# The two ends of a depth stream: last block's norm moved into the first turns, first x added back and stored block by block

## Chip, cores and metric

One core of one Trainium2 chip. The metric is the time on the device of one execution, in microseconds, as the median of several runs. TensorE (PE), VectorE (DVE), ScalarE (ACT) and GpSimd (POOL) each run their own list of instructions in order; SyncE (SP) issues the DMAs. They wait for each other through semaphores.

## The reference

The input x has 4 sequences of 512 tokens with 128 features. It goes through four pairs of a cross attention and a feed-forward part, each on the layer norm of x and each added to x. The last feed-forward part is itself a model with six layers. With `n = layernorm(x)`:

```
y = n
for i in range(6):
    y = attn_layer(shift_tokens(y), ...) + y      # 16 heads of 64, window of 32, rotary q and k with l2 norm
    y = ffn_layer(shift_tokens(y), ...) + y       # layer norm, W1, a * gelu(gate), W2
x = x + y
```

`shift_tokens` moves the second half of the features one token on. So the first x must be kept until the sixth layer is done, and each of the four sequences is independent of the others all the way.

## The kernel before

x lies in on-chip memory with features on the partitions and 4 blocks of 512 tokens (one block is one sequence) along the columns. The cross attentions and the earlier feed-forward parts run as stages. The last one, called the depth stream here, is one long software pipeline over 96 tiles of 128 tokens: 6 layers x 4 blocks x 4 tiles.

**The order.** The list `slots` (lines 975 to 987) holds entries `(kind, lag, k)`. In turn number T every engine walks this list and does, of each kind, its own share for tile T + lag; so one turn holds the qk products of tile T, the scores of tile T - 2, the softmax, values and output of tile T - 3, the output product and residual add of tile T - 4. Kinds that begin with f (the feed-forward layer) are done once for four tiles, for the block whose first tile is T + lag (`due`, line 991): `fxf` copies x shifted, `fin` transposes it, `fstat` and `fapp` take and apply the norm, `fback` transposes back, `fg` makes the two expert products and the gelu, `fstt` their product on VectorE, `fdown` the last product, `fres` (line 1315) adds it to x. Each engine works through its share strictly in this order.

**Norm of a block.** Five helpers do one layer norm (lines 226 to 266): TensorE transposes the block (`ln_pe_in`), VectorE takes statistics (`ln_stats`), GpSimd the power -1/2 (`ln_pool`), VectorE applies it (`ln_apply`), TensorE transposes back (`ln_pe_back`), ScalarE copies the result out of PSUM.

**The start of the stream.** The input norm of the stream (the norms of x that become y) is done inside the last cross attention, stage 3. `follow[3]` (line 284) says in which of its turns the norm of each block starts: block 0 in turn 10, 1 in turn 12, 2 in turn 16, 3 in turn 20. Block 3 gets its last residual add in turn 19, so its norm stands after all other work of the stage. ScalarE's kind `mx` (line 507) writes the normed block over x after its save has landed: SP copies each block to memory (`x_saved`, line 1432) as soon as its residual add is done. Each engine starts the stream when its share of stage 3 is over; ScalarE first loads the table set for logarithm and exp (line 1471). The stream's first instructions are the shift of tile 0 on ScalarE (kind `shift`, line 1170), which waits for block 0 only, and the product `qk` (line 1048). The scores of tile 0 (`sim`, turn 2) wait for all four normed blocks, as they use the PSUM banks of the norm.

**A turn's chain.** Per tile there are four rounds k of: `qk` on TensorE, `sq` on ScalarE (line 1187), the reduction `n2` (line 1241) and two rotation products `uw` on VectorE (lines 1266, 1270), `ad` on GpSimd. Round k + 2 waits for the `uw` of round k. Then `clamp` (line 1244) on VectorE, `rs` (logarithm and exp) on ScalarE (line 1190), `newton` (line 1247) on VectorE, `mul` on GpSimd, and the transposes `tr` on TensorE in the next turn.

**The end.** After the last turn SP waits for the last `fres`, loads the whole saved x (1 MB, line 1437) into the free room, VectorE adds it to x (line 1494) in one instruction over 2048 columns, and SP stores x to the output (line 1439).

Of the kernel before, what the change touches and what calls it, by code (L numbers as in the profile page):

```python
# [18 lines left out]
ACT = mybir.ActivationFunctionType  # L19
ALU = mybir.AluOpType  # L20
# [30 lines left out]
def program(nc, A, out, x_dram, cw_dram):  # L51
    ctx = ExitStack()
    with ctx:
# [227 lines left out]
                       ("pt", -2, 1), ("lb", "at", l), ("mb", "from", 1), ("mt", "from", 5), ("add", -4, 0),  # L281
                       ("q", n // 2, 0), ("sum", 0, 0), ("xn", "at", l), ("mx", "from", 1), ("mc", "from", 5)])

        follow = [{}, {}, {12: 0, 20: 1, 28: 2, 36: 3}, {10: 0, 12: 1, 16: 2, 20: 3}]

        def xwork(i):

# [21 lines left out]
        for i in range(4):  # L309
            if i < 2:  # L310
                ln_no.update({(2 * NB * i + NB + b): 2 * NB * i + NB + b for b in range(NB)})
            base = 2 * NB * i
            for kind, u, k in xwork(i):
                if kind in ("li", "mi"):
                    ln_no[2 * NB * i + NB * (kind == "mi") + u] = base
                    base += 1

        xring = {}
        for i in range(4):
# [615 lines left out]
        def rwkv_dve(dve, stage):  # L935
# [37 lines left out]
        TL = NB * NT  # L973
        SEQ = 4
        slots = [
# [7 lines left out]
            ("ot", -3, 0), ("shift", 1, 0), ("fres", -9, 0), ("sim", -2, 0), ("ad", 0, 2),  # L983
            ("qk", 0, 3), ("sq", 0, 3), ("ot", -3, 1), ("sim", -2, 1), ("fg", -8, 2), ("tr", -1, 2), ("n2", 0, 3),
            ("mul", -1, 3),
# [5 lines left out]
        def due(turn, kind, lag):  # L991

            tile = turn + lag
            if kind[0] == "f" and tile % SEQ:
                return None
            return tile

# [40 lines left out]
        def stream_pe(pe, L, J, kind, k):  # L1038
# [77 lines left out]
            elif kind == "ot":  # L1116
                pe.wait_ge(s["lot"], SLACK + T + 1)
                pe.wait_ge(s["ring_ev"], SLACK + ring_no(L, ("ot", J, k)) - 1)
                bank = ring_bank(("ot", J, k))
                for c in range(4):  # L1120
                    cc = 4 * k + c
                    mm = pe.transpose(bank[:, c * TT:(c + 1) * TT], lotok[:, 128 * cc:128 * cc + 128], ident)  # L1122
                mm.then_inc(s["ring_mm"], 1)
            elif kind == "wo":
                if first:
                    pe.wait_ge(d["lo"], 16 * lay + 16)
                pe.wait_ge(s["ring_ev"], SLACK + ring_no(L, ("ot", J, 1)) + 1)
                pe.wait_ge(s["lblk"], SLACK + T)
                pe.wait_ge(s["fh"], SLACK + L * 3 * NB + wo_at[J])
                carry_wait(pe)  # L1130
                for c in range(8):
                    mm = pe.matmul(ps[7][:, 0:TT], wlo[:, c * 128:(c + 1) * 128], oT[:, c, :],  # L1132
                                   start=(c == 0), stop=(c == 7))
                mm.then_inc(s["ly"], 1)
            elif kind == "fin":
                pe.wait_ge(s["xs_ffn"], SLACK + I + 1)
                pe.wait_ge(s["fblk"], SLACK + I)
                pe.wait_ge(s["xn"], SLACK + DEEP + I)
                ln_pe_in(pe, DEEP + I, xf, 6)
            elif kind == "fback":  # L1140
                ln_pe_back(pe, DEEP + I, 6)
            elif kind == "fg":
                w = DCH[k]
                if first and k == 0:
                    pe.wait_ge(d["ffn"], 48 * lay + 48)
                pe.wait_ge(s["xn"], SLACK + DEEP + I + 1)
                if k:
                    pe.wait_ge(s["gelu"], SLACK + 3 * I + k)
                carry_wait(pe)
                pe.matmul(ps[6][0:w, :], w1[:, DI + 128 * k:DI + 128 * k + w], xnT,  # L1150
                          start=True, stop=True).then_inc(s["f_mm"], 1)
                pe.wait_ge(s["fh"], SLACK + 3 * I + k)
                pe.wait_ge(s["lblk"], SLACK + L * TL + val_at[(J, k)])
                pe.matmul(ps[7][0:w, :], w1[:, 128 * k:128 * k + w], xnT,  # L1154
                          start=True, stop=True).then_inc(s["f_mm"], 1)
            elif kind == "fdown":
                pe.wait_ge(s["gelu"], SLACK + 3 * I + 3)
                pe.wait_ge(s["fh"], SLACK + 3 * I + 3)
                carry_wait(pe)
                for kk in range(3):  # L1160
                    w = DCH[kk]
                    mm = pe.matmul(ps[6][:, :], w2[0:w, kk * D:(kk + 1) * D], fhid[0:w, kk, :],  # L1162
                                   start=(kk == 0), stop=(kk == 2))
                mm.then_inc(s["fy"], 1)

        def stream_act(act, L, J, kind, k):
# [17 lines left out]
            elif kind == "sq":  # L1184
                act.wait_ge(s["qk_mm"], SLACK + n + 1)
                act.wait_ge(s["n2"], SLACK + n - 1)
                act.activation(sq[k % 2], ps[k % 2][:, :], ACT.Square).then_inc(s["sq"], 1)  # L1187
            elif kind == "rs":
                act.wait_ge(s["n2c"], SLACK + T + 1)
                act.activation(lnn[:, p, :], n2[:, p, :], ACT.Ln).then_inc(s["lnn"], 1)  # L1190
# [44 lines left out]
        def stream_dve(dve, L, J, kind, k):  # L1235
            T, t, lay = L * TL + J, J % NT, reads_layer(L, J)
            I, b = L * NB + J // NT, J % TL // NT
            n, p = 4 * T + k, J % 2
            if kind == "n2":
                dve.wait_ge(s["sq"], SLACK + n + 1)  # L1240
                dve.tensor_reduce(n2[:, p, 8 * k:8 * k + 8], heads(sq[k % 2]), AX.X, ALU.add).then_inc(s["n2"], 1)  # L1241
            elif kind == "clamp":
# [62 lines left out]
            elif kind == "fstt":  # L1305
                w = DCH[k]
                if J % TL == 0 and k == 0:
# [4 lines left out]
                carry_wait(dve)  # L1312
                dve.scalar_tensor_tensor(fhid[0:w, k, :], ps[7][0:w, :], lvec[0:w, 3 + k:4 + k],
                                         fgel[0:w, k % 2, :], ALU.add, ALU.mult).then_inc(s["fh"], 1)
            elif kind == "fres":
                dve.wait_ge(s["fy"], SLACK + I + 1)
                dve.scalar_tensor_tensor(x[:, b * BT:(b + 1) * BT], ps[6][:, :], lvec[:, 2:3],
                                         x[:, b * BT:(b + 1) * BT], ALU.add, ALU.add).then_inc(s["fblk"], 1)

        def stream_pool(pool, L, J, kind, k):  # L1320
# [1 line left out]
            I = L * NB + J // NT  # L1322
            n, p = 4 * T + k, J % 2
            u = uu[:, 4 * p + k, :]
            if kind == "ad":
                pool.wait_ge(s["uw"], SLACK + n + 1)
                pool.tensor_tensor(u, u, ww[:, k, :], ALU.add).then_inc(s["ad"], 1)  # L1327
            elif kind == "mul":
# [7 lines left out]
        def stream_sp(sp, L, J, kind, k):  # L1336
# [24 lines left out]
            elif kind == "wo" and last:  # L1361
                sp.wait_ge(s["ly"], SLACK + T + 1)
                carry_wait(sp)
                sp.dma_start(wlo, A["Wlo"][:, bass.ds((lay + 1) * LH * LD, LH * LD)]).then_inc(d["lo"], 16)
            elif kind == "fres" and J % TL == TL - NT and J < DEPTH * TL - NT:
                sp.wait_ge(s["fblk"], SLACK + I + 1)
                carry_wait(sp)
                sp.dma_start(w1, A["W1"][:, bass.ds((lay + 1) * 2 * DI, 2 * DI)]).then_inc(d["ffn"], 16)
# [35 lines left out]
        def _(sp):  # L1404
# [28 lines left out]
            for b in range(NB):  # L1433
                sp.wait_ge(d[f"save{b}"], 16)
            stream(sp, stream_sp)
            sp.wait_ge(s["fblk"], SLACK + NB * DEPTH)
            sp.dma_start(room[:, 0:TOK], x_dram).then_inc(d["save"], 16)
            sp.wait_ge(s["total"], SLACK + 1)
            sp.dma_start(out, x[:, :]).then_inc(d["out"], 16)
            sp.wait_ge(d["out"], 16)  # L1440

        @block.gpsimd
        def _(pool):
# [31 lines left out]
        def _(dve):  # L1475
# [13 lines left out]
            xattn_dve(dve, 3, X3)  # L1489
            dve.memset(xf[64:128, 0:1], 0.0).then_inc(s["xf0"], 1)  # L1490
            stream(dve, stream_dve)
            dve.wait_ge(d["save"], 16)
            dve.wait_ge(s["fblk"], SLACK + NB * DEPTH)
            dve.tensor_tensor(x[:, :], room[:, 0:TOK], x[:, :], ALU.add).then_inc(s["total"], 1)

        @block.tensor
        def _(pe):
# [123 lines left out]
```

## Time and profile before

| | |
|---|---|
| timed runs (3) | 3245.43, 3245.56, 3249.16 us; median 3245.56 |
| profiled execution | 3254.4 us, span of its instructions 3252.8 us |
| mean granted TensorE clock | 0.973 |
| busy | PE 2997.3 us (92%), DVE 2018.0 (62%), ACT 1569.8 (48%), POOL 1475.9 (45%) |
| depth stream | about 1408 to 3241 us of the span |

The times of single instructions come from the profiled execution alone; its span begins at 0. In a timeline each row gives the start, the length, the engine, the line, the operation, what it writes and reads, how often, and in square brackets how long the engine stood idle before it and what ended that. A clock of 1.00 is 2.4 GHz, 0.50 is 1.2 GHz.

### The profile page before, as it was taken

How to read it: one execution, taken by the hardware profiler on the slowest of the kernel's cores; microseconds unless marked ns; L12 is line 12 of the kernel's file. 1: busy time of each engine (PE TensorE's matmuls, PEld its weight loads, DVE VectorE, ACT ScalarE, POOL GpSimd, SP SyncE). 2: the span in 40 equal slices, each digit the busy share in tenths (PEclk: the TensorE clock that was granted, in tenths of full speed). 3: DMA queues.
4: the chain of work that ended last, by engine and by line, in shares of the span. 5: the costliest groups of instructions: out<-in, count | busy, mean ns of one | idle time of the engine just before them, and what ended most of it. 6: DMA issues, size and time to landing. Idle time of an engine off the chain costs nothing. (4 is left out here: it accounts for less than half of the span.)

```text
span 3252.8 us, 86973 instructions
## 1 busy us (share of the span) xinstructions
PE 2997.3 (92%) x35892; PEld 1692.2 (52%) x35892; DVE 2018.0 (62%) x3837; ACT 1569.8 (48%) x2839; POOL 1475.9 (45%) x1249
## 2 busy tenths in 40 slices
PE   6889987799999999879999999999999999999996
PEld 3544444454444444535555555555555555555554
DVE  6742244465222222668777777788777777877783
ACT  2522234455222222456666556666666656655663
POOL 5724421122444444345545445545554454454451
PEclk9989998899999999899999999999999999999997
DMA  2023300001544443011111111211111111111110
GB/s 82 1 79 120 120 21 1 1 9 36 154 119 121 122 123 92 7 27 35 34 49 35 38 32 48 48 29 43 46 35 35 48 35 42 28 49 47 28 35 27
DMA packets 66102, 169.11 MB, mean 52 GB/s; under 512 B 14385, under 2 KB 34002, under 8 KB 56882
## 3 DMA queue, kind: packets, MB, share of 16 engines
q1 hardware_dynamic: 65714, 163.56, 19.6%
q8 instruction: 289, 4.73, 0.6%
q14 instruction: 99, 0.81, 0.1%
HBM read 110.49 MB, written 2.69 MB: 35 GB/s over the span
## 5 line engine op out<-in xcount | busy, mean ns | idle before, releaser
L1327 POOL TENSOR_TENSOR arena<-arena 128x512 f32<-128x512 f32 x384 | 487.5, 1270 | 763.6 <-DVE arena L1270 763.4
L1215 ACT ACTIVATE arena<-ps 128x512 f32<-128x512 f32 x960 | 561.3, 595 | 317.7 <-PE ps L1055 152.1
L841 POOL TENSOR_TENSOR arena<-arena 128x512 f32<-128x512 f32 x280 | 353.6, 1263 | 408.2 <-PE ps L799 274.2
L824 DVE TENSOR_TENSOR arena<-ps,arena 128x512 f32<-128x512 f32 x280 | 193.8, 692 | 535.1 <-PE ps L793 529.1
L1048 PE MATMUL ps<-arena 128*128 128x512 f32 x768 | 408.5, 614 | 30.7 <-issue 29.4
L814 ACT ACTIVATE arena<-ps 128x512 f32<-128x512 f32 x280 | 167.2, 597 | 551.5 <-PE ps L791 551.5
L1331 POOL TENSOR_TENSOR arena<-arena,rs 128x512 f32<-128x512 f32 x384 | 400.2, 1042 | 59.3 <-DVE rs L1254 59.3
L1241 DVE TENSOR_REDUCE n<-arena 128x8 f32<-128x512 f32 x384 | 256.1, 667 | 175.8 <-ACT arena L1187 175.5
L1187 ACT ACTIVATE arena<-ps 128x512 f32<-128x512 f32 x384 | 228.8, 596 | 223.6 <-PE ps L1048 223.0
L799 PE MATMUL ps<-arena 128*128 128x512 f32 x560 | 286.0, 593 | 5.0 <-POOL arena L841 5.0
L791 PE MATMUL ps<-arena 128*128 128x512 f32 x560 | 286.0, 592 | 0.0
L793 PE MATMUL ps<-arena 128*128 128x512 f32 x560 | 286.0, 592 | 0.0
L1055 PE MATMUL ps<-cst,arena 128*128 128x128 f32 x1536 | 245.5, 282 | 19.0 <-POOL arena L1331 16.7
L1270 DVE TENSOR_TENSOR arena<-ps,arena 128x512 f32<-128x512 f32 x384 | 261.5, 681 | 0.0
L1266 DVE TENSOR_TENSOR arena<-ps,arena 128x512 f32<-128x512 f32 x384 | 260.9, 680 | 0.0
L1055 PEld LDWEIGHTS ps<-cst,arena 128*128 128x128 f32 x1536 | 169.6, 140 | 165.2 <-POOL arena L1331 76.0
L1132 PEld LDWEIGHTS ps<-arena 128*128 128x128 f32 x1536 | 180.3, 193 | 77.1 <-issue 77.0
L1064 PE MATMUL ps<-arena 128*64 128x512 f32 x768 | 207.8, 619 | 5.0 <-DMA arena<-in_Wqkv 2.9
L228 POOL TENSOR_TENSOR rstd<-var,neghalf 128x4 f32<-128x4 f32 x56 | 57.9, 1034 | 334.8 <-DVE var L252 334.8
L1132 PE MATMUL ps<-arena 128*128 128x128 f32 x1536 | 198.5, 283 | 1.7 <-ACT arena L1215 0.8
L1292 DVE TENSOR_TENSOR arena<-ps,lrc 128x1024 f32<-128x1024 f32 x96 | 117.6, 1225 | 131.3 <-PE ps L1111 127.4
L1111 PEld LDWEIGHTS ps<-arena 64*32 64x32 f32 x12288 | 134.8, 106 | 103.6 <-issue 103.3
(195 smaller groups left out, 4681.0 us busy)
## 6 DMA issues: line engine op xcount, KB each, us to landing
arena<-arena SPq DMA_DIRECT2D x384, 128.0 KB, 2.6
arena<-cw_M SPq DMA_DIRECT2D x35, 768.0 KB, 5.9
arena<-cw_M SPq DMA_DIRECT2D x34, 512.0 KB, 5.7
arena<-cw_M SPq DMA_DIRECT2D x14, 1024.0 KB, 5.3
arena<-cw_M SPq DMA_DIRECT2D x43, 256.0 KB, 4.6
arena<-in_Wqkv SPq DMA_DIRECT2D x36, 256.0 KB, 3.0
arena<-in_M2gu SPq DMA_DIRECT2D x48, 128.0 KB, 2.1
arena<-in_M2dn SPq DMA_DIRECT2D x48, 64.0 KB, 2.0
```

Source lines behind the costliest of these rows:

```text
L791: pe.matmul(ps[4 + st % 2][:, :], wgu[:, r, 0:128], xna[:, j * BT:(j + 1) * BT], start=True, stop=True).then_inc(s["gu_mm"], 1)
L793: pe.matmul(ps[6 + st % 2][:, :], wgu[:, r, 128:256], xna[:, j * BT:(j + 1) * BT], start=True, stop=True).then_inc(s["gu_mm"], 1)
L799: pe.matmul(ps[j][:, :], wdn[:, r, :], hid[:, v % 3, :], start=False, stop=False, skip_group_check=True).then_inc(s["dn_mm"], 1)
L841: pool.tensor_tensor(hid[:, st % 3, :], gup[:, st % 2, :], cwb[m][r][:, j * BT:(j + 1) * BT], ALU.mult).then_inc(s["hid"], 1)
L1048: pe.matmul(ps[k % 2][:, :], xs[:, at:at + TT], wqkv[:, k * HALF:(k + 1) * HALF], start=True, stop=True).then_inc(s["qk_mm"], 1)
L1055: mm = pe.transpose(bank[:, c * TT:(c + 1) * TT], uu[:, 4 * (J % 2) + k, c * 128:(c + 1) * 128], ident)
L1132: mm = pe.matmul(ps[7][:, 0:TT], wlo[:, c * 128:(c + 1) * 128], oT[:, c, :], start=(c == 0), stop=(c == 7))
L1215: act.activation(dst, src, ACT.Copy).then_inc(s["ring_ev"], 1)
L1266: dve.tensor_tensor(heads(u), heads(ps[k % 2][:, :]), cos.to_broadcast([128, 8, LD]), ALU.mult)
L1270: dve.tensor_tensor(halves(w), halves(ps[k % 2][:, :])[:, :, ::-1, :], sin.rearrange("p l (a e) -> p l a e", a=2).to_broadcast([128, 8, 2, ...
L1327: pool.tensor_tensor(u, u, ww[:, k, :], ALU.add).then_inc(s["ad"], 1)
L1331: pool.tensor_tensor(heads(u), heads(u), rs[:, p, 8 * k:8 * k + 8].unsqueeze(2) .to_broadcast([128, 8, LD]), ALU.mult).then_inc(s["rope"], 1)
```

## The change

**At the start.** Block 3 is taken out of `follow[3]`, so stage 3 does no norm for it. The stream gets two kinds: `yi` with lag 0 and `yb` with lag -1, due for tile 0 alone, that is in turns 0 and 1. `yi` comes behind the first `qk` of its turn: TensorE waits for block 3's residual add and transposes the block into bank 4, VectorE takes the statistics, GpSimd the power. `yb` comes behind the first `qk` of turn 1: VectorE applies the norm, TensorE transposes back, ScalarE waits for the save and copies the block over x. In the lists of VectorE and ScalarE `yi` and `yb` stand ahead of everything that they do of `rs`, `newton` and `n2` in that turn.

**At the end.** In the last layer, for each block b: SP, at `fxf`, loads block b of the saved x into 512 columns of `qks` (the scales of q and k, used up by then), after the add of the block before. A new kind `fsum` (lag -8, between the second `fstt` and `fstat`) adds it on VectorE to x, after ScalarE has read x for the feed-forward layer. `fres` then adds the layer's output as before, and SP stores block b to the output. After the last turn SP waits only for the four stores.

```diff
-        follow = [{}, {}, {12: 0, 20: 1, 28: 2, 36: 3}, {10: 0, 12: 1, 16: 2, 20: 3}]
+        follow = [{}, {}, {12: 0, 20: 1, 28: 2, 36: 3}, {10: 0, 12: 1, 16: 2}]
...
+        ln_no[NB * Y + NB - 1] = DEEP - 1
...
         slots = [
-            ("exp", -3, 0), ("qk", 0, 0), ("rs", -1, 0), ("tr", -2, 3), ("sq", 0, 0), ("newton", -1, 0), ("mul", -1, 0),
+            ("exp", -3, 0), ("qk", 0, 0), ("yi", 0, 0), ("yb", -1, 0), ("rs", -1, 0), ("tr", -2, 3), ("sq", 0, 0),
+            ("newton", -1, 0), ("mul", -1, 0),
...
-            ("tr", -1, 1), ("mul", -1, 2), ("fg", -8, 1), ("uw", 0, 2), ("fstt", -8, 1), ("fstat", -7, 0),
+            ("tr", -1, 1), ("mul", -1, 2), ("fg", -8, 1), ("uw", 0, 2), ("fstt", -8, 1), ("fsum", -8, 0), ("fstat", -7, 0),
...
-            if kind[0] == "f" and tile % SEQ:
+            if kind[0] == "f" and tile % SEQ or kind[0] == "y" and tile:
                 return None
@@ stream_pe
+            elif kind == "yi":
+                pe.wait_ge(s["blk"], SLACK + NB * Y)
+                pe.wait_ge(s["xn"], SLACK + DEEP - 1)
+                ln_pe_in(pe, DEEP - 1, x[:, block_of(NB - 1)], 4)
+            elif kind == "yb":
+                ln_pe_back(pe, DEEP - 1, 4)
@@ stream_act
+            elif kind == "yb":
+                act.wait_ge(s["ln_back"], SLACK + DEEP)
+                act.wait_ge(d[f"save{NB - 1}"], 16)
+                act.activation(x[:, block_of(NB - 1)], ps[4][:, :], ACT.Copy).then_inc(s["xn"], 1)
+                act.sem_inc(s["yblk"], 1)
@@ stream_dve
+            if kind == "yi":
+                ln_stats(dve, DEEP - 1, 4)
+            elif kind == "yb":
+                ln_apply(dve, DEEP - 1, 4)
...
+            elif kind == "fsum":
+                if J >= (DEPTH - 1) * TL:
+                    dve.wait_ge(d["save"], 16 * b + 16)
+                    dve.wait_ge(s["xs_ffn"], SLACK + I + 1)
+                    dve.tensor_tensor(x[:, block_of(b)], qks[:, 0:BT], x[:, block_of(b)], ALU.add)\
+                       .then_inc(s["total"], 1)
             elif kind == "fres":
+                if J >= (DEPTH - 1) * TL:
+                    dve.wait_ge(s["total"], SLACK + b + 1)
@@ stream_pool
+            if kind == "yi":
+                ln_pool(pool, DEEP - 1)
@@ stream_sp
+            elif kind == "fxf" and J >= (DEPTH - 1) * TL:
+                b = J % TL // NT
+                sp.wait_ge(s["total"], SLACK + b)
+                if b == 0:
+                    sp.wait_ge(s["tabs"], SLACK + 6)
+                sp.dma_start(qks[:, 0:BT], x_dram[:, block_of(b)]).then_inc(d["save"], 16)
+            elif kind == "fres" and J >= (DEPTH - 1) * TL:
+                b = J % TL // NT
+                sp.wait_ge(s["fblk"], SLACK + I + 1)
+                sp.dma_start(out[:, block_of(b)], x[:, block_of(b)]).then_inc(d["out"], 16)
...
             stream(sp, stream_sp)
-            sp.wait_ge(s["fblk"], SLACK + NB * DEPTH)
-            sp.dma_start(room[:, 0:TOK], x_dram).then_inc(d["save"], 16)
-            sp.wait_ge(s["total"], SLACK + 1)
-            sp.dma_start(out, x[:, :]).then_inc(d["out"], 16)
-            sp.wait_ge(d["out"], 16)
+            sp.wait_ge(d["out"], NB * 16)
...
             stream(dve, stream_dve)
-            dve.wait_ge(d["save"], 16)
-            dve.wait_ge(s["fblk"], SLACK + NB * DEPTH)
-            dve.tensor_tensor(x[:, :], room[:, 0:TOK], x[:, :], ALU.add).then_inc(s["total"], 1)
```

## Rows read from the trace of the kernel before

**Rows 1.** Busy time by stretches: from:to, length, engines, granted clock (PEclk), DMA share, GB/s

```profile
core 0: us, PE busy (x) PEld busy (x) DVE busy (x) ACT busy (x) POOL busy (x), PEclk, DMA share, GB/s
1410.00:1421.00 11.00, 4.55 (x10) 1.51 (x10) 3.20 (x15) 3.09 (x5) 1.01 (x1) 0.53 0.04 14
1421.00:1470.00 49.00, 41.14 (x521) 18.79 (x520) 39.12 (x66) 26.78 (x54) 30.98 (x27) 0.97 0.20 45
1470.00:3190.00 1720.00, 1644.25 (x30509) 1007.99 (x30508) 1353.49 (x2424) 1045.15 (x1940) 863.82 (x764) 1.00 0.16 38
3210.00:3233.00 23.00, 13.77 (x100) 9.17 (x85) 5.08 (x16) 5.20 (x7) 1.02 (x1) 0.50 0.00 1
```

**Rows 2.** Timeline of the last 17 us of the span

```profile
3236.54 0.75 DVE L1313 SCALAR_TENSOR_TENSOR arena<-ps,lvec,arena 85x512 f32<-85x512 f32 x1 [1.28 <-PE ps L1154]
...
3240.24 0.75 DVE L1317 SCALAR_TENSOR_TENSOR x<-ps,lvec,x 128x512 f32<-128x512 f32 x1 [2.95 <-PE ps L1162]
3241.02 0.33 SPq L1437 DMA_DIRECT2D arena<-x_saved  x1
3246.02 2.29 DVE L1494 TENSOR_TENSOR x<-arena,x 128x2048 f32<-128x2048 f32 x1 [5.02 <-DMA arena<-x_saved]
3248.34 0.35 SPq L1439 DMA_DIRECT2D out_x<-x  x1
```

**Rows 3.** Timeline of the end of stage 3 and of the stream's turn 0

```profile
1406.21 0.60 ACT L542 ACTIVATE arena<-ps 128x512 f32<-128x512 f32 x1 [0.69 <-PE ps L463]
...
1408.12 0.75 DVE L646 SCALAR_TENSOR_TENSOR x<-ps,L3bo,x 128x512 f32<-128x512 f32 x1 [6.06 <-PE ps L471]
...
1408.93 0.65 PE L232 MATMUL ps<-cst,x 128*128 128x128 f32 x4 [0.85 <-DVE x L646]
...
1411.07 0.17 DVE L252 TENSOR_SCALAR var<-mv 128x4 f32<-128x4 f32 x1
...
1412.36 1.37 DVE L258 TENSOR_SCALAR arena<-ps,mv,rstd 128x128 f32<-128x128 f32 x4 [1.12 <-POOL rstd L228]
...
1413.78 1.11 PE L238 MATMUL ps<-cst,arena 128*128 128x128 f32 x4 [4.20 <-DVE arena L258]
...
1414.93 0.60 ACT L507 ACTIVATE x<-ps 128x512 f32<-128x512 f32 x1 [8.12 <-PE ps L238]
1415.55 1.28 ACT L1471 ACT_TABLE_LOAD   x1
...
1417.57 2.05 PE L1048 MATMUL ps<-arena 128*128 128x512 f32 x2 [2.67 <-issue]
...
1420.28 0.69 DVE L1241 TENSOR_REDUCE n<-arena 128x8 f32<-128x512 f32 x1 [6.44 <-ACT arena L1187]
...
1425.13 1.10 PE L1048 MATMUL ps<-arena 128*128 128x512 f32 x2 [0.61 <-DVE arena L1270]
...
1428.70 0.17 DVE L1244 TENSOR_SCALAR n<-n 128x32 f32<-128x32 f32 x1
...
1429.43 0.75 DVE L1247 TENSOR_TENSOR nt<-rs 128x32 f32<-128x32 f32 x1 [0.56 <-ACT rs L1192]
```

**Rows 4.** DMA issues by line: output and input, queue, count, KB each, us to landing

```profile
x_saved<-x SPq DMA_DIRECT2D x4, 256.0 KB, 2.2
...
out_x<-x SPq DMA_DIRECT2D x1, 1024.0 KB, 3.9
```

**Rows 5.** One line's view, of L1432 (the saves of x) and of L962

```profile
DMA to landing us min/median/max: 2.1/2.2/3.6
...
L962 DVE TENSOR_TENSOR x<-arena,x x4: 691/692/693, 556.7 to 598.7; 128x512 f32<-128x512 f32 x4
```

**Rows 6.** Timeline of VectorE in the last layer, blocks 0 and 2

```profile
3043.27 0.69 DVE L1241 TENSOR_REDUCE n<-arena 128x8 f32<-128x512 f32 x1 [2.48 <-ACT arena L1187]
...
3188.22 1.23 DVE L1275 TENSOR_REDUCE lmx<-ps 128x16 f32<-128x1024 f32 x1 [2.17 <-PE ps L1088]
...
3200.51 0.74 DVE L1317 SCALAR_TENSOR_TENSOR x<-ps,lvec,x 128x512 f32<-128x512 f32 x1
```

More of the change, by code:

```diff
@@ L1238, in stream_dve @@
             n, p = 4 * T + k, J % 2
-            if kind == "n2":
+            if kind == "yi":
+                ln_stats(dve, DEEP - 1, 4)
+            elif kind == "yb":
+                ln_apply(dve, DEEP - 1, 4)
+            elif kind == "n2":
                 dve.wait_ge(s["sq"], SLACK + n + 1)
@@ L1324, in stream_pool @@
             u = uu[:, 4 * p + k, :]
-            if kind == "ad":
+            if kind == "yi":
+                ln_pool(pool, DEEP - 1)
+            elif kind == "ad":
                 pool.wait_ge(s["uw"], SLACK + n + 1)
@@ L1364, in stream_sp @@
                 sp.dma_start(wlo, A["Wlo"][:, bass.ds((lay + 1) * LH * LD, LH * LD)]).then_inc(d["lo"], 16)
-            elif kind == "fres" and J % TL == TL - NT and J < DEPTH * TL - NT:
+            elif kind == "fxf" and J >= (DEPTH - 1) * TL:
[8 more added lines that the diff above has]
+                sp.dma_start(out[:, block_of(b)], x[:, block_of(b)]).then_inc(d["out"], 16)
+            elif kind == "fres" and J % TL == TL - NT:
                 sp.wait_ge(s["fblk"], SLACK + I + 1)
```

## The prediction

> **What bounds the kernel now.** I read the stages first. In the long middle of the depth stream TensorE is busy 1644 of 1720 us at a granted clock of 1.00, VectorE 1353 [rows 1]: the stream's steady turns are TensorE's, and the change adds nothing to TensorE there. What it can win lies at the two ends, where every engine waits. I read the timeline of each end in order of time.
>
> At the end, the last residual add starts at 3240.24; then come, one after the other, the load of the saved first x (issued 3241.02), one VectorE add of 2.29 us from 3246.02, and the store (issued 3248.34) [rows 2]. The span ends at 3252.8, so 11.78 us pass after the load's issue in which TensorE does nothing.
>
> At the start, TensorE's last matmul of the cross attention frees the add of block 3 at 1408.12. Then block 3's norm runs alone: transposes, statistics to 1411.24, the power on GpSimd, apply, transposes back, ScalarE's copy to 1415.53. Behind it ScalarE loads a table and shifts tile 0, and the first qk product starts at 1417.57, the first reduction of its squares at 1420.28 [rows 3]. The granted clock over 1410 to 1421 is 0.53, nearly all at the lower level of 1.2 GHz, after TensorE had stood idle from 1409.58 [rows 1, 3].
>
> **The end, step by step.** The load and the add leave the path; what stays is a store of a quarter of the size. A 256 KB store of x has a median of 2.2 us from issue to landing (2.1 to 3.6), the 1024 KB store took 3.9 [rows 4, 5]; 3248.34 + 3.9 = 3252.24, so 0.56 us lie behind the landing. New end: 3241.02 + 2.2 + 0.56 = 3243.8. Gain 11.78 − 2.76 = **9.0 us**; 7.6 with the slowest of those four stores, 9.1 with the fastest.
>
> The Trainium skill ("DMA: Bandwidth & Descriptors", section "Bandwidth") speaks against the cut: it says to batch copies to a mebibyte or more, because each copy carries a cost that does not shrink with it. By the formula that the page gives for another issue path (2.0 us plus bytes over 436e3) the last quarter would be estimated at 2.6 us and the sum 0.4 us smaller. The rows agree with the direction (a quarter of the bytes for more than half of the time), but three of the four stores are no longer at the end.
>
> What is added there: per block a load into idle memory, a VectorE add of 512 columns (fsum), a store. The nearest row for the add is the 128x512 add of two on-chip operands, 0.69 us [rows 5]. It stands behind the second expert product (fstt 1), where VectorE waits next: 2.48 us before 3043.27 in block 0's turn (the same in block 1's), 2.17 us before 3188.22 in block 2's, 1.28 us before 3236.54 in block 3's [rows 2, 6]. So 0 us; if that cover is gone, up to 4 x 0.69 = 2.8 us. Less than nothing is excluded, as no instruction leaves those turns. fsum waits for its load, with fstt 2, the reductions and rotations queued behind it on VectorE. The load is issued one turn ahead; for block 3 SP is free for it once block 2's residual add has ended at 3201.25 [rows 6], and fsum comes at 3235.3: 34 us for a copy that took 5.0 at four times the size [rows 2]. SP's wait for each residual add holds only the value copies queued behind it, and these wait for the next turn's values anyway, with two more turns to their reader: 0 as well.
>
> **The start, step by step.** With block 3's norm out of the way ScalarE is free after its last copy, 1406.81; the table load follows (1.28, to 1408.11), then the shift of tile 0. From the load's end to the first qk product were 0.74 us (1416.83 to 1417.57), so the product starts at 1408.85; at full clock it takes 1.10 us like the one at 1425.13 [rows 3], to 1409.95. Now come block 3's transposes, 0.65 us, its add being done since 1408.87: 1410.6. VectorE's statistics take 1.66 us from the transposes' end (1409.58 to 1411.24), and stand ahead of the first reduction in its order: they end at 1412.26, and the first reduction starts at about 1412.3 instead of 1420.28. Advance 8.0 us. The power on GpSimd (VectorE waited 1.12 us for it) is over before the first rotation reaches that engine.
>
> Turn 0 then took 8.42 us from there to its clamp (1420.28 to 1428.70), of which TensorE ran the first part at 1.2 GHz; a product cost 0.95 us more at that level (2.05 against 1.10), of which I let half come back, 0.5, since VectorE's own work paces the turn. Advance at the clamp 8.5 us.
>
> Turn 1 begins with a new wait. VectorE applies the norm (1.37), TensorE transposes (0.65 at full clock), ScalarE copies (0.60), and only then may ScalarE start the logarithm of tile 0's norms, on which VectorE's Newton step and all that is queued behind it hang. Before, clamp to Newton took 0.73 (1428.70 to 1429.43). With hand-offs of about 0.1 the detour is 1.37 + 0.65 + 0.60 + 0.1 = 2.7 us, on the path. ScalarE's copy also waits for block 3's save, issued near 1408.9 and landed after 3.6 us at the worst [rows 5], nine microseconds early. Start: 8.5 − 2.7 = **5.8 us**. Bounds: 8.5 if the detour hides beside other work, and 3.4 if TensorE stays at 1.2 GHz: the first product then takes 2.05 instead of 1.10, both sets of transposes 1.11 instead of 0.65, and the 0.5 is not won (0.95 + 0.92 + 0.5 less). I take the middle one, since TensorE enters at full clock and is idle for no stretch like that of 4.2 us before 1413.78 [rows 3].
>
> **The sum.** 9.0 + 5.8 = 14.8 us. The profiled execution took 3254.4 us with a span of 3252.8; it would become 3239.6. The three timed runs lie at 3245.43 to 3249.16, median 3245.56, so the profiled one is 8.8 us above them, which no row explains; I take the difference over to the median: 3245.56 − 14.8 = **3230.8 us**. Bounds: 8.5 + 9.1 = 17.6 gives 3228.0; 3.4 + 7.6 − 2.8 = 8.2 gives 3237.4.
>
> **The rivals.**
> 1. *Only the end pays.* The fill is bound by its third and fourth turn, whatever the first does; the start returns all. For: turns 0 to 3 have TensorE busy 41 of 49 us [rows 1]. Against: those turns follow turn 1 in order and each starts from its clamp. 9.0 us, 3236.6.
> 2. *The detour hides.* 8.5 + 9.0 = 17.5, 3228.1. Against: ScalarE's order puts the copy ahead of the logarithm.
> 3. *The table load holds ScalarE longer than its row.* It is now what the first shift waits for, while ScalarE's next instruction is the shift. For this kernel the row speaks against: from the load's end both shifts and the hand-off to TensorE fit into 0.74 us [rows 3]. Were a drain as long as the load's own 1.28 hidden in the old idle, the first product would slip by that: 13.5, 3232.0.
> The Trainium skill ("ScalarE: Activation LUTs", section "What ACT_TABLE_LOAD costs") says 1283 ns for the load, which the trace has, and a drain of some 1380 ns for each switch of sets, which no idle time in these rows shows; by it the sum would be estimated at 13.4.
> 4. *The clock stays low through the fill: slower.* The new fill puts gaps between TensorE's first products; the grant falls to 1.2 GHz in them, does not come back, and turns 0 to 3 run at half speed. For: in the drain TensorE stays at 0.50 for 23 us with work in more than half of them, 13.8 us [rows 1]. Against: over 1421 to 1470 the grant is 0.97. Price: 41.14 us of TensorE's work doubled is 82.3 in place of 49, 33 us more; less the 14.8, 3263.9. It decides once about 22 us of that stretch run low (14.8 of 33).
> 5. *The end doesn't come block by block:* earlier stores are held on SP and land with the last one, so the end is that of a 1024 KB store: 11.78 − 3.9 − 0.56 = 7.3, with the start 13.1, 3232.5. Against: nothing of SP's work stands between block 2's residual add and the end [rows 2, 6], and block 2's store is issued 40 us before the last.
>
> **How the numbers follow.** Forecast 0.62, rival 1 0.14, rival 2 0.07, rival 3 0.07, rival 4 0.05, rival 5 0.05. The range runs from 3227, just below rival 2 and the sum's best bound, to 3240: rival 1 with the slow store and uncovered adds is 4.8 us, 3240.8, and the runs of before scatter 3.6 us upward. Rival 4 stays outside. A measurement of this kernel can tell about 0.2%, 6.5 us. Faster by more: all but rival 4 and the low ends of rival 1 and of the forecast, 0.86; within: 0.09; slower: 0.05.
>
> **What would show it.** Behind the last residual add, one 256 KB store and nothing of VectorE, 2.8 us to the end of the span. Before each last-layer fstt 2, one add of about 0.69 us inside the old idle time. The first qk product within 1 us of the cross attention's last matmul at a grant of 1.00; statistics ahead of the first reduction; in turn 1 VectorE idle some 1.3 us between apply and Newton. Wrong, if the first clamp comes less than 6 us earlier behind block 3's add, if the grant falls in turns 0 to 3, or if a turn of the last layer grows.

## The result, and the profile after

The changed kernel took 3230.43 us (median of 5 runs, 3228.74 to 3236.67), the kernel before on the same chip 3247.58 (5 runs, 3245.43 to 3251.63): 0.9949 of it (95% interval [0.9937, 0.9962]; so in all brackets below), that is 16.6 us less (12.3 to 20.5). A second set later (e9) gave 0.9955 [0.9942, 0.9968]. 3230.8 had been forecast from the earlier median of 3245.56, within 3227 to 3240.

The profiled execution took 3232.89 us with a span of 3230.5, 22.3 less than the 3252.8 before. Three parts make it up. 4.82 us lie ahead of the change: the last residual add of stage 3 starts at 1403.30 instead of 1408.12 [rows 3]; the instructions that lead to it are the same, and over the fourteen profiles of this case that start lies anywhere from 1400.0 to 1408.1. From that add to the last residual add of the stream it is 1824.02 us instead of 1832.12, 8.10 less. From there to the end of the span it is 3.18 instead of 12.56, 9.38 less. So 17.5 us fall behind the point where the change begins. Of the 8.10, 6.72 are there at turn 1's clamp and 7.41 at turn 3's (54.94 us behind the add instead of 62.35); the rest lies in the middle of the stream, where the change puts nothing but the loads, adds and stores of the last layer and which scatters by more than that ("The base", below).

**The start.** The timeline of the changed kernel from stage 3's last residual add (L648) into turn 1; it answers to [rows 3].

```profile
1402.01 1.28 ACT L1505 ACT_TABLE_LOAD   x1
1403.30 0.75 DVE L648 SCALAR_TENSOR_TENSOR x<-ps,L3bo,x 128x512 f32<-128x512 f32 x1 [6.06 <-PE ps L473]
1403.30 0.31 ACT L1189 ACTIVATE arena<-x 64x128 f32<-64x128 f32 x1
...
1404.03 1.10 PE L1051 MATMUL ps<-arena 128*128 128x512 f32 x2 [0.77 <-issue]
...
1404.96 0.60 PE L232 MATMUL ps<-cst,x 128*128 128x128 f32 x4
...
1405.60 0.89 DVE L244 BATCH_NORM_STATS2 stats<-ps 128x6 f32<-128x128 f32 x4 [1.43 <-PE ps L232]
...
1407.13 0.68 DVE L1259 TENSOR_REDUCE n<-arena 128x8 f32<-128x512 f32 x1
...
1415.11 0.17 DVE L1262 TENSOR_SCALAR n<-n 128x32 f32<-128x32 f32 x1
1415.19 1.36 DVE L258 TENSOR_SCALAR arena<-ps,mv,rstd 128x128 f32<-128x128 f32 x4
...
1416.61 0.66 PE L238 MATMUL ps<-cst,arena 128*128 128x128 f32 x4 [2.51 <-DVE arena L258]
...
1417.30 0.60 ACT L1200 ACTIVATE x<-ps 128x512 f32<-128x512 f32 x1 [4.02 <-PE ps L238]
1417.92 0.23 ACT L1204 ACTIVATE lnn<-n 128x32 f32<-128x32 f32 x1
...
1418.45 0.19 DVE L1265 TENSOR_TENSOR nt<-rs 128x32 f32<-128x32 f32 x1 [1.89 <-ACT rs L1206]
...
1419.01 0.68 DVE L1259 TENSOR_REDUCE n<-arena 128x8 f32<-128x512 f32 x1
```

The first qk product (L1051) starts 0.73 us behind the add, at full clock (1.10 us for two), where before it stood 9.45 behind (1417.57) and took 2.05. Block 3's transposes and statistics now lie under and right behind it, and the first reduction (L1259) starts 3.83 us after the add instead of 12.16. The clamp of turn 0 (L1262) comes at 11.81 instead of 20.58. Then the new wait is seen: VectorE idle for 1.89 us, while the norm is applied, transposed back and copied, before Newton's first product (L1265).

**The end.** The timeline of the changed kernel from block 3's added first x (L1337) to the last instruction; it answers to [rows 2].

```profile
3222.19 0.68 DVE L1337 TENSOR_TENSOR x<-arena,x 128x512 f32<-128x512 f32 x1
...
3223.55 0.75 DVE L1331 SCALAR_TENSOR_TENSOR arena<-ps,lvec,arena 85x512 f32<-85x512 f32 x1 [0.68 <-PE ps L1163]
...
3227.32 0.75 DVE L1343 SCALAR_TENSOR_TENSOR x<-ps,lvec,x 128x512 f32<-128x512 f32 x1 [3.02 <-PE ps L1171]
3228.10 0.34 SPq L1402 DMA_DIRECT2D out_x<-x  x1
```

Behind the last residual add there is one store of a quarter, issued at 3228.10; 2.40 us later the span ends. Block 3's add of the first x takes 0.68 us, and VectorE still idles 0.68 before the product behind it (L1331), where it had idled 1.28 before [rows 2]: the add lies inside the old wait.

**The clock.** Two stretches of the changed kernel: the new fill and the drain. A row gives from:to, length, busy time of PE, PEld, DVE, ACT and POOL, granted clock of TensorE ("the grant" below), DMA share and GB/s.

```profile
1403.00:1416.00 13.00, 8.12 (x23) 2.38 (x22) 10.39 (x27) 5.11 (x11) 5.56 (x5) 1.00 0.24 61
3195.00:3220.00 25.00, 15.43 (x173) 10.62 (x171) 6.26 (x19) 6.28 (x9) 1.02 (x1) 0.53 0.00 1
```

The start of the stream ran at 0.53 of full speed before [rows 1] and runs at 1.00 now; the drain is unchanged at about half.

### The profile page after: what moved, and what is told of

It reads as the page before. It is cut to its first block and busy times, and to the rows that moved or that the text cites. A ratio compares the mean times of both kernels' runs of the same rounds, so it can differ in the third digit from the quotient of the medians.

```text
span 3230.5 us, 86990 instructions
## 1 busy us (share of the span) xinstructions
PE 2989.4 (93%) x35892; PEld 1689.2 (52%) x35892; DVE 2015.8 (62%) x3840; ACT 1568.7 (49%) x2839; POOL 1476.9 (46%) x1249
## 5 line engine op out<-in xcount | busy, mean ns | idle before, releaser
L1051 PE MATMUL ps<-arena 128*128 128x512 f32 x768 | 406.8, 611 | 30.5 <-issue 28.0
L1259 DVE TENSOR_REDUCE n<-arena 128x8 f32<-128x512 f32 x384 | 256.1, 667 | 169.7 <-ACT arena L1196 169.4
```

Of the source, the lines that this page charges most:

```text
L1051: pe.matmul(ps[k % 2][:, :], xs[:, at:at + TT], wqkv[:, k * HALF:(k + 1) * HALF], start=True, stop=True).then_inc(s["qk_mm"], 1)
```

## The experiments

The places of the stream in us from the start of stage 3's last residual add, and the end counted from the start of the last residual add, one profiled execution each:

| kernel | first reduction | clamp, turn 0 | Newton | first reduction, turn 1 | clamp, turn 1 | end |
|---|---|---|---|---|---|---|
| before | 12.16 | 20.58 | 21.31 | 22.43 | 30.96 | 12.56 |
| changed | 3.83 | 11.81 | 15.15 | 15.71 | 24.24 | 3.18 |
| e1, start only | 3.83 | 11.81 | 15.14 | 15.70 | 24.23 | 12.31 |
| e2, end only | 12.16 | 21.77 | 22.49 | 23.61 | 33.53 | 3.19 |
| e3, split norm | 3.82 | 11.80 | 13.17 | 13.72 | 25.17 | 3.23 |
| e4, first x left out | 3.83 | 11.81 | 15.60 | 16.16 | 25.17 | 3.42 |
| e6, old start, clock up | 10.75 | 18.74 | 19.47 | 20.59 | 30.39 | 12.39 |
| e8, split norm, clock up | 3.83 | 11.80 | 13.16 | 13.72 | 22.51 | 3.20 |

**Each end alone.** e1 is the changed kernel with the old end; e2 has the old start. The edits against the changed kernel, in short and partly in words:

```diff
 # e1
-    fsum, the loads at fxf, the store of each block
+    load of the saved x, one add over 2048 columns, one store
 # e2
-        follow = [..., {10: 0, 12: 1, 16: 2}]
+        follow = [..., {10: 0, 12: 1, 16: 2, 20: 3}]
-    ("yi", 0, 0), ("yb", -1, 0) in slots
```

> The changed kernel with its end undone: block 3's norm inside turns 0 and 1, but the first x loaded, added and stored as a whole behind the last residual add. Theory A (both ends pay, and add up): from the start of block 3's residual add to the clamp of turn 1 about 24.2 us, as in the changed kernel (before 31.0), from the start of the last residual add to the span's end about 12.6 us as before; the time 6 to 8 us under before. Rival B (the later turns absorb the start, only the end pays): the same 24.2 us at the start, but the time within 2 us of before.

> The changed kernel with its start undone: block 3's norm in the cross attention, the end block by block. Theory A: block 3's residual add to the clamp of turn 1 about 31.0 us as before, last residual add to the span's end about 3.2 us; the time 9 to 10 us under before, and with the gain of the start alone it sums to the changed kernel's 17 us within the scatter. Rival B: the time 15 us or more under before, as the whole gain is the end's.

Against a before of 3245.87 (17 runs) e1 took 3237.61, 0.9973 [0.9963, 0.9982], and e2 3236.54, 0.9973 [0.996, 0.9985]. By the medians they gain 8.3 and 9.3, together 17.6, where the whole change gains 17.2. By the intervals e1 gains 5.8 to 12.0 and e2 4.9 to 13.0: so the start alone does gain, the end alone is not the whole, and that the two add up is shown to within some microseconds.

One place of e2 came out otherwise: its start is the code of before, yet turn 1's clamp stands at 33.53 and not at the 31.0 expected. In turn 0 the low grant lasted longer (the third to sixth qk product took 3.05 us for 2.31, the clamp came 1.19 later), and in turn 1 it fell again. TensorE in turn 1 of e2, then of the kernel before, behind the same idle 1.83 us:

```profile
1431.97 0.65 PE L1056 MATMUL ps<-cst,arena 128*128 128x128 f32 x4 [1.83 <-POOL arena L1357]
1432.69 1.90 PE L1049 MATMUL ps<-arena 128*128 128x512 f32 x2
```

```profile
1431.81 0.66 PE L1055 MATMUL ps<-cst,arena 128*128 128x128 f32 x4 [1.83 <-POOL arena L1331]
1432.52 1.10 PE L1048 MATMUL ps<-arena 128*128 128x512 f32 x2
```

So the old start scatters too, and the 6.72 us at turn 1's clamp compare two executions in which the grant held in turn 1.

**The adds taken out.** e4 leaves out loading and adding the first x; the stores by block stay.

```diff
-    loads of block b of the saved x at fxf
-    fsum: dve.tensor_tensor(x, arena, x, ALU.add)
+    fsum: dve.sem_inc(s["total"], 1)
```

> The changed kernel without the four loads of the saved x and the four adds (the first x is not added to the result, this part of the computation is left out). Theory A (loads and adds lie in idle time): time and last-layer turns as in the changed kernel within 1 us, last residual add to the span's end 3.2 us. Rival D (the adds, 0.68 to 0.90 us each, push VectorE's later work in turns 88 and 92 and in the drain): 1.5 to 3 us faster than the changed kernel.

3228.27 us, 0.9945 [0.9928, 0.9961]: not to be told from the changed kernel. The profiles say it more finely: between the last layer's residual adds of blocks 0, 1 and 2 there are 74.46 and 65.22 us in the changed kernel, 74.18 and 65.02 in e4 without the adds and 74.70 and 64.84 in the kernel before, so no block grew by an add's 0.68 or more, though over the other profiles the same two intervals scatter by about that much. The profile of e4 brought something else. The timeline of TensorE in turn 1 of e4:

```profile
1418.55 1.11 PE L238 MATMUL ps<-cst,arena 128*128 128x128 f32 x4 [2.51 <-DVE arena L258]
1419.59 1.98 PE L1067 MATMUL ps<-arena 128*64 128x512 f32 x4
```

The same four transposes behind the same idle 2.51 us took 0.66 in the changed kernel and take 1.11 here, at 1.2 GHz; turn 1's clamp comes at 25.17 instead of 24.24. The start is the same code in both.

**One store at the end.** e5 keeps the adds by block and stores x whole, to weigh the size of the last store.

```diff
+    if b == NB - 1: sp.dma_start(out, x[:, :])
-    sp.wait_ge(d["out"], NB * 16)
+    sp.wait_ge(d["out"], 16)
```

> The changed kernel with one store of 1024 KB behind the last residual add instead of four of 256 KB; loads and adds of the first x stay block by block. Theory A (the last store's size is what is left on the path): last residual add to the span's end about 5.2 us (0.78 + 3.9 + 0.56) instead of 3.2, start as in the changed kernel. Rival E (the cut into blocks costs as much in fixed parts as it saves in bytes): within 0.4 us of 3.2.

Its last residual add and store, and the line view of that store (us from issue to landing):

```profile
3223.09 0.75 DVE L1343 SCALAR_TENSOR_TENSOR x<-ps,lvec,x 128x512 f32<-128x512 f32 x1 [3.02 <-PE ps L1171]
3223.86 0.34 SPq L1403 DMA_DIRECT2D out_x<-x  x1
...
DMA to landing us min/median/max: 3.8/3.8/3.8
```

The span ends at 3228.1, 5.01 us behind the start of that add, where the changed kernel has 3.18: cutting the store in four is worth 1.8 us of the 9.4, the absent load and add 7.6 (one profile). The one timed run, 3229.92, cannot show 1.8.

**The clock's part in the start.** e6 is the kernel before with 23 products of a tile of zeros on TensorE in the gaps around block 3's norm (15 before the transposes back, 8 behind):

```diff
+    if i == 3 and u == NB - 1:
+        for _ in range(15):
+            pe.matmul(ps[6][:, :], zerob[:, 0:128], zerob[:, :], start=True, stop=True)
     ln_pe_back(...)
+    the same, 8 times
```

> The kernel before with 15 products of zeros (bf16, 512 columns, nothing reads them) on TensorE in the wait ahead of block 3's transposes back and 8 behind them, so that TensorE has work while it waited. Theory A (a part of the old start was the low clock): granted clock 1.00 over the old start, second transposes 0.65 instead of 1.11, first qk product 1.10 instead of 2.05, block 3's add to the first reduction 10.8 us instead of 12.16, to the clamp of turn 0 about 18.6 instead of 20.6 (2 of the 8.8 us that the change brings there). Rival F (the wait alone, the clock beside it): the clamp of turn 0 within 0.5 us of 20.6 although the clock is up.

The windows of e6 over its old start, and the first qk product and reduction:

```profile
1400.00:1412.00 12.00, 9.28 (x39) 3.82 (x39) 4.86 (x18) 3.69 (x6) 1.01 (x1) 1.00 0.06 22
```

```profile
1409.00 1.10 PE L1054 MATMUL ps<-arena 128*128 128x512 f32 x2 [0.95 <-issue]
...
1410.76 0.69 DVE L1247 TENSOR_REDUCE n<-arena 128x8 f32<-128x512 f32 x1 [5.03 <-ACT arena L1193]
```

At full clock the old order reaches the first reduction at 10.75 instead of 12.16 and the clamp at 18.74 instead of 20.58. Of the 8.77 us that the change gains at that clamp, 1.84 are thus the clock and 6.9 the order. At turn 1's clamp only 0.57 of the 1.84 is left (30.39 for 30.96), as in turn 1 of e6 the grant fell behind an idle 1.82 us, as in e2, and two qk products took 2.05 us. The one timed run, 3238.52 against 3247.65, is lower by far more than either and shows neither.

**The detour cut in two.** In e3 VectorE applies the norm in turn 1 as in the changed kernel, and a new kind `yc`, placed behind `newton` in the list, transposes and copies. e8 adds 11 products of zeros ahead of those transposes.

```diff
+    ("newton", -1, 0), ("yc", -1, 0), ("mul", -1, 0)
-    elif kind == "yb":      # TensorE, ScalarE
+    elif kind == "yc":
 # e8, in yc on TensorE
+    for _ in range(11): pe.matmul(ps[6][:, :], zerob[:, 0:128], zerob[:, :], ...)
```

> The changed kernel with the second half of the moved norm split: VectorE applies it at the start of turn 1 as now, but TensorE's transposes back and ScalarE's copy stand behind ScalarE's logarithm and VectorE's Newton step. Theory A (the detour through TensorE and ScalarE is on the path of turn 1, 1.89 us of VectorE's idle time before Newton): clamp of turn 0 to the first reduction of turn 1 falls from 3.90 to about 2.1 to 2.7 us, the clamp of turn 1 comes 1.2 to 1.8 us earlier behind block 3's add (about 22.7 instead of 24.2), time 1 to 2 us under the changed kernel. Rival C (turn 1 is paced by GpSimd's products and the detour lies beside them): the clamp of turn 1 within 0.4 us of 24.2.

> As e3_split_norm, with 11 products of zeros on TensorE (nothing reads them) in its wait ahead of the transposes back in turn 1. In e3_split_norm and e4_no_first_x the granted clock fell to 0.50 in that wait, in the changed kernel and e1_start_only it did not. Theory A (the split saves the detour of 1.9 us on VectorE, and the low clock gave it back in e3_split_norm): clock 1.00 through turn 1, the clamp of turn 1 about 22.3 us behind block 3's add (24.2 in the changed kernel, 25.2 in e3_split_norm). Rival C (turn 1 is paced by GpSimd's products): 23.8 or more even at the full clock.

First TensorE and VectorE in e3, then TensorE in e8, behind the wait for the applied norm:

```profile
1417.45 1.11 PE L238 MATMUL ps<-cst,arena 128*128 128x128 f32 x4 [2.51 <-DVE arena L258]
1417.87 0.68 DVE L1259 TENSOR_REDUCE n<-arena 128x8 f32<-128x512 f32 x1
...
1420.40 2.08 PE L1051 MATMUL ps<-arena 128*128 128x512 f32 x2
...
1423.14 0.69 DVE L1259 TENSOR_REDUCE n<-arena 128x8 f32<-128x512 f32 x1 [3.41 <-ACT arena L1196]
```

```profile
1416.37 2.54 PE L1144 MATMUL ps<-zerob 128*128 128x512 bf16 x11
1419.05 0.66 PE L238 MATMUL ps<-cst,arena 128*128 128x128 f32 x4
```

The split brings turn 1's first reduction 2.0 us forward (13.72 for 15.71). In e3 the clock had fallen in the idle 2.51 us, products took 2.08 instead of 1.10, and VectorE waited 3.41 us for the second reduction: at turn 1's clamp nothing is left (25.17). With TensorE kept on zeros, 22.51: 1.7 us earlier than in the changed kernel, and 1.6 earlier still at turn 5's clamp (87.21 for 88.81). In the time the 1 to 2 us cannot be seen for either: e3 3224.72, 0.9933 [0.9911, 0.9956]; e8 3229.9, 0.9949 [0.9932, 0.9965].

**Newton's first product on ScalarE.** e7 replaces VectorE's square by ScalarE's; e10 is e8 and e7 together.

```diff
+    act.activation(nt[:, :], rs0[:, p, :], ACT.Square).then_inc(s["nt"], 1)
-    dve.tensor_tensor(nt, rs0, rs0, ALU.mult)
```

> The changed kernel with the first Newton product (the square of the estimate, 128x32, two on-chip operands) done by ScalarE right behind its exponential instead of VectorE. Theory G (VectorE's small product stands 0.56 us longer than its work wherever GpSimd is in a product of its own: 745 ns in the median, 180 ns where GpSimd is idle): logarithm to scaled estimate falls from about 1.75 to 1.4 us in every turn, and as GpSimd's products and the transposes hang on it, the time falls by 3 to 15 us. Rival H (the middle of the stream is TensorE's, the chain of the estimate lies beside it): time within 2 us of the changed kernel.

> e8_split_warm and e7_square_on_act in one: the norm split, TensorE kept at work in its wait of turn 1, the first Newton product on ScalarE. Theory A with G: clamp of turn 1 about 22.3 us behind block 3's add (2 less than the changed kernel), and 4 us from the Newton step in the stream: 5 to 7 us under the changed kernel. Rival H (the stream takes both back, as TensorE paces it): within 3 us of it.

e7 took 3225.94, 0.9937 [0.9922, 0.9952], e10 3231.11, 0.9954 [0.9942, 0.9966]; e9, the changed kernel once more beside e10, 3230.67. For e10 5 to 7 us less than the changed kernel had been expected, and they are not there. One of the two with the same edit is below the changed kernel and one is not, so whether it gains stays open. The timeline of a turn of e7 shows that a part of the wait only moved: the next product (L1269) takes 0.41 us, and ends as GpSimd's running product does.

```profile
2015.41 1.27 POOL L1357 TENSOR_TENSOR arena<-arena 128x512 f32<-128x512 f32 x1 [4.26 <-DVE arena L1290]
...
2016.31 0.41 DVE L1269 SCALAR_TENSOR_TENSOR nt<-nt,n 128x32 f32<-128x32 f32 x1 [0.89 <-ACT nt L1209]
```

> The changed kernel itself once more, beside the next two. Theory A: block 3's add to the clamp of turn 0 again 11.8 us and last residual add to the span's end 3.2; to the clamp of turn 1 24.2 where the clock holds in the wait of turn 1, about 25.2 where it falls, by chance; time 16 to 18 us under before. Rival (part of the measured gain was the execution's scatter): 12 us or less.

3230.67 us (6 runs, 3224.32 to 3234.92) against 3245.27: 14.6 us less, by the interval 10 to 19, so a little under the 16 to 18 expected, and the rival's 12 or less is not excluded by this set alone. The places are the same to 0.01 us: 3.83, 11.81, 15.15, 24.24, 3.18.

**The drain at full clock.** The stretch that neither kernel touches. e11 is e10 with products of zeros in TensorE's gaps behind the last attention tile and in the last feed-forward layer; e12 is the changed kernel with these alone.

```diff
+    tail = {("pt",1,0): 7, ("ot",1,0): 6, ("wo",1,0): 3,
+            ("fin",4,0): 8, ("fback",4,0): 18, ("fg",4,0): 4}
+    for _ in range(tail.get((kind, DEPTH * TL - J, k), 0)):
+        pe.matmul(ps[0][:, :], zerob[:, 0:128], zerob[:, :], start=True, stop=True)
```

> e10_all, with products of zeros on TensorE (46 of 512 columns, bf16, nothing reads them) in its waits of the last three turns, 0.7 to 4.2 us each. In the changed kernel the granted clock is 0.50 for most of that drain (the last output product takes 3.76 us there against 1.98 at full clock, each set of transposes 1.12 against 0.65, each expert product 2.05 against 1.10). Theory (the drain's end is a chain on which these stand): clock 1.00 to the last residual add, the stretch from the last output product's start to the last residual add (25.3 us) 4 to 6 us shorter, the time by as much under e10_all. Rival I (the products of zeros delay the chain by more than the clock brings, or the clock falls all the same): no shorter.

> The changed kernel with the products of zeros of e11_warm_tail in the drain, and nothing else. Theory (the drain is a chain on TensorE's clock, and nothing behind it takes a gain back): the stretch from the last residual add but one of the attention to the last residual add about 25.2 us, as in e11_warm_tail (29.3 to 31.3 in the changed kernel), time 4 to 6 us under the changed kernel, as low as e11_warm_tail. Rival H (the split norm and the Newton step of e11_warm_tail gave its gain): the stretch 25.2 us too, but the time within 2 us of the changed kernel's.

The windows of e12 over its drain:

```profile
3195.00:3222.00 27.00, 24.52 (x226) 12.12 (x225) 8.79 (x22) 9.35 (x13) 1.02 (x1) 1.00 0.01 1
```

The grant is 1.00 where the changed kernel has 0.53. From the last but one attention add to the last residual add it is 25.2 us in both, against 31.3 and 29.3 in the two profiles of the changed kernel and 27.5 to 31.3 in the others without these products (28.0 in e8). The length goes with the grant over just this stretch. The changed kernel, its second profile (e9) and e1:

```profile
3195.99:3227.32 31.33, 20.99 (x178) 11.97 (x178) 7.40 (x21) 8.22 (x11) 1.02 (x1) 0.62 0.00 1
3190.02:3219.32 29.30, 18.89 (x178) 10.29 (x178) 7.40 (x21) 8.12 (x11) 1.02 (x1) 0.77 0.00 1
3193.03:3220.49 27.46, 16.96 (x178) 8.86 (x178) 6.80 (x20) 8.12 (x11) 1.02 (x1) 0.88 0.00 1
```

All fourteen profiles keep this order: grants of 0.62 to 0.67 go with 31.0 to 31.3 us, 0.77 with 29.1 to 29.3, 0.82 with 28.0 to 28.3, 0.88 with 27.5, 1.00 with 25.2. The times are 3226.74, 0.994 [0.9928, 0.9951], and 3226.94, 0.994 [0.9926, 0.9953]. They have the lowest medians beside e3 and e7 and the shorter drain is seen, but the intervals overlap with the changed kernel's. About 3.8 us less than e9 by the medians (for e12, 2.8 when each is set against its own runs of before) is likely and not established.

## Why the prediction came out

**Which mechanism.** Both ends pay, as forecast. *Only the end pays* laid the limit on the third and fourth turn; it falls with turn 3's clamp, 7.41 us earlier behind the add, and with e1's time. *The detour hides* gives a time inside the measured interval, so the time cannot tell; it falls by the trace: VectorE idles 1.89 us for the copy and the logarithm behind it, and e3 takes 2.0 us out by putting the copy later.

**How near.** The gain was 16.6 us where 14.8 was forecast. That the forecast time lies 0.4 us from the measured one is luck: the median of before came out 2.0 us above the one that the forecast started from, and the gain was reckoned about as much too small.

**The end, 9.0 forecast, 9.38 found.** From the last store's issue to the end of the span it is 2.40 us instead of the 2.76 forecast: that store landed after 2.0 where 2.2 was taken, and 0.4 follow where 0.56 was taken. The four stores took 2.0 to 3.7, median 2.3, much as the saves had [rows 5]. By the Trainium skill's formula ("DMA: Bandwidth & Descriptors", "Anatomy of one DMA — SWDGE (gpsimd) path"), made for another issue path, they would be estimated at 2.6 us and e5's whole one at 4.4; 2.3 and 3.8 were measured, so the measurements decide. The direction holds, over half the time for a quarter of the bytes, and e5 shows that the cut pays all the same, since only the last store stands on the path. Rival 5 falls: block 2's store was issued at 3188.30 and landed 2.0 us later, 40 us before the end.

**The adds at nothing.** They lie in the old waits, at 0.68 to 0.90 us each instead of 0.69. The timeline of block 0's turn in the changed kernel:

```profile
3026.66 1.27 POOL L1355 TENSOR_TENSOR arena<-arena 128x512 f32<-128x512 f32 x1 [3.10 <-DVE arena L1288]
...
3027.59 0.90 DVE L1337 TENSOR_TENSOR x<-arena,x 128x512 f32<-128x512 f32 x1
...
3027.89 1.50 POOL L1359 TENSOR_TENSOR arena<-arena,rs 128x512 f32<-128x512 f32 x1
...
3030.15 0.69 DVE L1259 TENSOR_REDUCE n<-arena 128x8 f32<-128x512 f32 x1 [1.67 <-ACT arena L1196]
```

VectorE still waits 1.67 us for the next reduction's input, of 2.48 before [rows 6].

**The start, 5.8 forecast, 6.72 found.** The terms one by one. First reduction: 8.0 forecast, 8.33 found. Clamp of turn 0: 8.5, and 8.77. The detour: 2.7 net, and 2.05, which is where the term was mis-sized. Clamp to Newton's start grew by 2.61 as reckoned (0.73 to 3.34). But behind it Newton's first product took 0.19 us instead of the 0.75 of [rows 3]. The line view of that product before the change (ns, min/median/max), and the timeline of its turn 1:

```profile
L1247 DVE TENSOR_TENSOR nt<-rs x96: 177/745/759, 1429.4 to 3176.9; 128x32 f32<-128x32 f32 x96
```

```profile
1439.24 1.27 POOL L1327 TENSOR_TENSOR arena<-arena 128x512 f32<-128x512 f32 x1
...
1439.83 0.73 DVE L1247 TENSOR_TENSOR nt<-rs 128x32 f32<-128x32 f32 x1 [0.56 <-ACT rs L1192]
```

The product is a short one (0.18) that in 51 of 96 cases ends with GpSimd's running product, as here (1439.24 + 1.27 = 1440.51, its own end 1440.56). The detour let GpSimd finish first, so 0.56 us of it came back. I had carried the 0.75 along unseen, as the price of the instruction.

**A step that missed.** "TensorE enters at full clock and is idle for no stretch like that" was to exclude the low clock. The wait for the applied norm is 2.51 us long, and over it the grant held in the changed kernel, e1, e5 and e9 and fell in e3, e4, e7 and e12, with turn 1's clamp at 25.2 to 25.5 instead of 24.2. So in four of eight profiles the prediction's own sign of being wrong, a grant that falls in turns 0 to 3, was there; in the profile of the changed kernel it held, which is luck. The mechanism of rival 4 thus does occur, for one turn and 1 us, and the start is then worth 5.4 to 5.8 us (e12, e4) against the same profile of before. Its forecast, that the clock stays low through the fill, fell everywhere: it had come back by turn 2 (in e10 and e11 it fell in turn 3, behind an idle 2.4 us, and was back after some 3 us). The lower bound of the start, 3.4, was the right place to keep it, and the reason given for the middle value was not good.

**The table load.** Rival 3 falls. The shift starts at 1403.30, 0.01 us behind the load's end (1402.01 + 1.28); the drain of some 1380 ns of which the Trainium skill ("ScalarE: Activation LUTs", "What ACT_TABLE_LOAD costs") tells is not seen on either side of it: ScalarE's last copy ahead of the load ends 0.02 us before it (1401.39 + 0.60).

**The base.** The gap of 8.8 us between the profiled execution and the median, carried over unexplained, lies in part behind the fill: from turn 3's clamp to the last residual add the profile before has 1769.8 us and the changed one 1769.1, while e9, the same code as the latter, has 1762.3, and e1, e2, e8 and e10 have 1759.8 to 1764.6. Part of this is the drain's clock: its last stretch takes 31.3 us in the first two, 29.3 in e9 and 27.5 in e1 and e2. What is left, 1738.5 and 1737.8 against 1733.0 in e9 and 1732.3 in e1, is TensorE's steady middle, and what causes it stays open. Such a scatter in stretches of the same code is also why gains of 1 to 2 us (e3, e8, e5) cannot be read from medians of a few runs.

## To carry to other kernels

At the two ends of this pipeline every engine waited, and what was taken off there came off the total, as far as the scatter lets one see: read both ends in order of time and ask of each serial step whether another block's work can stand over it. A duration in a row can hold a wait for another engine, so before carrying it over look at the shortest of its line and at what ends together with it. Where TensorE must wait a few microseconds, the clock of the products behind the wait is a term of its own, which one profile cannot settle, and in e6, e8, e11 and e12 products of zeros in the gap kept it.

## What the runs showed of the hardware

Before the change, Newton's first product (VectorE, two on-chip operands, 128x32) took about 0.75 us in 51 of 96 cases, and in all of these it ended 0.04 to 0.06 us after GpSimd's running product did; in the other 45, at about 0.18, it began as GpSimd's product was ending. The 128x512 add of the first x, with two on-chip operands, took 0.90 where it met GpSimd's products (blocks 0 and 1) and 0.68 where GpSimd was idle (blocks 2 and 3), and GpSimd's next product took 1.50 and 1.49 instead of 1.04. This agrees with the Trainium skill ("SBUF — State Buffer", "SBUF: two separate sides"): a VectorE instruction with two on-chip inputs and a GpSimd one that reads the same memory exclude each other for the whole of an instruction.

TensorE's grant after the same idle 2.51 us differed between executions: it held in four profiles and fell to 1.2 GHz in four, at a price of 1 us. After an idle 1.83 us of the old start it held in the kernel before and fell in e2, and after 1.82 in e6. And in the drain it fell in all twelve profiles without products of zeros there, at differing times, and the chain took 27.5 to 31.3 us according to the grant; products of zeros held it at 1.00, and the chain took 25.2.
